# Sturm counts by signs of minors, and leaf sweeps that begin while the tridiagonal matrix is turned

## What was changed

The second bisection counts by signs of leading minors: a step multiplies the last minor by the next diagonal term and adds the one before it times the negated squared coupling, for both ends in one instruction. Every fifth row starts a new group by a division by the minor before. At the end signs of neighbours are compared, over the full width, and the changes are summed. The instructions that turn the matrix become a stage with late sweep slots between them, with no fixed delay ahead of the late sweeps. ScalarE does the roots of a late sweep, then two groups of reflector copies, and so on. The new buffers' allocations and the old form of the turning, whose instructions are the same, are left out below.

```diff
+                if call == 2:
+                    ch.wait()
+                    ch.mark(TS(NC[:, 0, :], nE2[:, 0:HALF_N], -COUPLED, None, ALU.min))
+                    ch.mark(TS(NC[:, 1, 1:HALF_N], nE2[:, HALF_N + 1:N][:, ::-1], -COUPLED, None, ALU.min))
...
+                def minors(tried):
+
+                    Q = Qs[:, 0:N * tried].rearrange("p (g i k) -> p g i k", g=2, k=tried)
+                    flat = Qs[:, 0:N * tried].rearrange("p (b r) -> p b r", b=N // MINORS)
+                    flags = FL[:, 0:N // MINORS * (MINORS + 1) * tried].rearrange("p (b r) -> p b r", b=N // MINORS)
+                    here, ahead = flags[:, :, tried:(MINORS + 1) * tried], flags[:, :, 0:MINORS * tried]
+                    by_q = mt[:, 0, :, 0:tried]
+                    by_e = mt[:, 1, :, 0:tried], mt[:, 2, :, 0:tried]
+                    over, held = mr[:, 0, :, 0:tried], mr[:, 1, :, 0:tried]
+                    both = mt[:, 1:3, 0, 0:tried]
+
+                    def coupling(i):
+                        return NC[:, :, i].unsqueeze(2).broadcast_to([P, 2, tried])
+
+                    for g, rows in ((0, a[:, 0:HALF_N]), (1, a[:, HALF_N:N][:, ::-1])):
+                        ch.mark(TT(Q[:, g], by_shift(rows, HALF_N, tried), by_row(sg[:, 0:tried], HALF_N, tried), ALU.subtract))
+                        yield
+                    ch.mark(dve.memset(flags[:, :, 0:tried], 0.0))
+                    for i in range(1, HALF_N):
+                        begins, after_begin, more = i % MINORS == 0, i % MINORS == 1, i + 1 < HALF_N
+                        ch.wait()
+                        ch.mark(TT(by_q, Q[:, :, i, :], Q[:, :, i - 1, :], ALU.mult))
+                        if begins:
+                            ch.mark(dve.reciprocal(over, Q[:, :, i - 1, :]))
+                        elif more:
+                            ch.mark(TT(by_e[(i + 1) % 2], Q[:, :, i - 1, :], coupling(i + 1), ALU.mult))
+                        yield
+                        ch.wait(back=1 if begins or more else 0)
+                        ch.mark(TT(Q[:, :, i, :], by_q, coupling(i) if after_begin else by_e[i % 2], ALU.add))
+                        if begins:
+                            ch.wait(back=1)
+                            ch.mark(TS(held, over, 1e30, -1e30, ALU.min, ALU.max))
+                            yield
+
+                            ch.wait()
+                            ch.mark(TT(Q[:, :, i, :], Q[:, :, i, :], held, ALU.mult))
+                        yield
+                    ch.wait()
+                    ch.mark(TT(both, Q[:, 0, HALF_N - 2:HALF_N, :], Q[:, 1, HALF_N - 2:HALF_N, :], ALU.mult))
+                    yield
+                    ch.wait()
+                    ch.mark(STT(out=Q[:, 0, HALF_N - 1, :], in0=both[:, 0, :], scalar=nE2[:, HALF_N:HALF_N + 1],
+                                in1=both[:, 1, :], op0=ALU.mult, op1=ALU.add))
+                    yield
+                    ch.wait()
+                    ch.mark(TS(here, flat, 0.0, None, ALU.is_lt))
+                    yield
+                    middle_ = FL[:, (N // 2 // MINORS * (MINORS + 1) - 1) * tried:N // 2 // MINORS * (MINORS + 1) * tried]
+                    last_ = FL[:, (N // MINORS * (MINORS + 1) - 1) * tried:N // MINORS * (MINORS + 1) * tried]
+                    ch.wait()
+                    ch.mark(TT(middle_, middle_, last_, ALU.not_equal))
+                    yield
+                    ch.wait()
+                    ch.mark(TT(flat, here, ahead, ALU.not_equal))
+                    yield
+                    ch.wait()
+                    ch.mark(dve.tensor_reduce(cnt[:, 0:tried], shifted(Qs, N, tried).rearrange("p i k -> p k i"), AX, ALU.add))
+                    yield
+                    ch.wait()
+
+                counted_by = counts if call == 1 else minors
...
-                yield from counts(TRIED_FIRST)
+                yield from counted_by(TRIED_FIRST)
...
-                yield from counts(TRIED)
+                yield from counted_by(TRIED)
...
+            def matrix_turned():
+
+                ch.mark(dve.tensor_copy(TR[0:1, N + 1:N + 1 + STEPS], SG[0:1, :]))
+                yield
+                ch.mark(TT(TR[0:1, 1:1 + STEPS], SB[0:1, :], SB[0:1, :], ALU.mult))
+                ch.mark(dve.tensor_copy(TR[0:1, 2 * N - 1:2 * N], x_(STEPS, 1)))
+                yield
+
+                dve.wait_ge(s_A, STEPS)
+                ch.mark(dve.tensor_copy(TR[0:1, N - 1:N], A1[0:1, 0:1]))
+
+                dve.wait_ge(s_end, 1)
+                ch.mark(dve.tensor_copy(TR[0:1, 0:1], bank[3][0:1, 16:17]))
+                ch.wait(back=3)
+                ch.mark(TT(TR[0:1, 1:1 + STEPS], TR[0:1, 1:1 + STEPS], xy[0:1, :], ALU.mult))
+                yield
+                ch.wait()
+                TS(TR[0:1, 0:N], TR[0:1, 0:N], 1.0, None, ALU.add).then_inc(s_T, 1)
+
+                X = F[:, 3:3 + 3 * STEPS].rearrange("p (k g) -> p k g", g=3)[0:N, :, 0]
+                ch.mark(TT(V[0:N, :], X, SB[0:N, :], ALU.mult))
+                yield
+                ch.wait()
+                TT(V[0:N, :], ident[0:N, 1:N - 1][:, ::-1], V[0:N, :], ALU.subtract).then_inc(s_V, 1)
+                for _ in range(5):
+                    yield
+
+                dve.wait_ge(s_T, 2)
+                ch.mark(dve.tensor_copy(T[:, :], bank[3][:, 0:2 * N + 1]))
+                for _ in range(3):
+                    yield
+                VV = bank[2][0:STEPS, 0:STEPS]
+
+                dve.wait_ge(s_G, 1)
+                ch.mark(TT(VL[0:STEPS, :], VV, ident[0:STEPS, 0:STEPS], ALU.mult))
+                yield
+                ch.wait()
+                ch.mark(dve.tensor_reduce(dg[0:STEPS, 0:1], VL[0:STEPS, :], AX, ALU.add))
+                yield
+                ch.wait()
+                ch.mark(dve.reciprocal(dg[0:STEPS, 1:2], dg[0:STEPS, 0:1]))
+                yield
+                ch.wait()
+                ch.mark(TS(dg[0:STEPS, 2:3], dg[0:STEPS, 1:2], -2.0, None, ALU.mult))
+                yield
+                ch.wait()
+                STT(out=PW[0:STEPS, 0, :], in0=VV, scalar=dg[0:STEPS, 2:3], in1=above[0:STEPS, 0:STEPS],
+                    op0=ALU.mult, op1=ALU.mult).then_inc(s_L, 1)
...
             def late_sweeps():
 
-                for j in range(LATE_FROM):
-                    yield
                 for j in range((STEPS - SWEEP_AT) * SLOTS, SWEEPS * 2 * SLOTS):
                     sweep_part(j)
                     yield
...
+            run(matrix_turned(), sweeps)
             run(bisect(ch, 2, N, a, e, an, bank[2][:, 0:1]), sweeps)
             for _ in sweeps:
                 pass
...
-            for j in range(FACTORS):
+
+            def power(j):
+
                 act.wait_ge(s_pw, j + 3)
                 if j < FACTORS - 1:
                     act.activation(WT[0:STEPS, :], bank[6][0:STEPS, 0:N], ACT.Copy)
@@ -1836,13 +1925,17 @@
                 else:
                     act.activation(WT[0:STEPS, :], bank[6][0:STEPS, 0:N][:, ::-1], ACT.Copy,
                                    scale=dg[0:STEPS, 2:3]).then_inc(s_pc, 1)
-            act.wait_ge(s_pw, FACTORS + 3)
-            act.activation(QT[0:N, :], bank[5][0:N, 0:N], ACT.Copy).then_inc(s_Q, 1)
 
             for s in range((STEPS - SWEEP_AT) // 2, SWEEPS):
                 leaf_sign(s)
                 leaf_root(s)
                 leaf_entries(s)
+                late = s - (STEPS - SWEEP_AT) // 2
+                for j in range(2 * late, min(2 * late + 2, FACTORS)):
+                    power(j)
+                if late == FACTORS // 2:
+                    act.wait_ge(s_pw, FACTORS + 3)
+                    act.activation(QT[0:N, :], bank[5][0:N, 0:N], ACT.Copy).then_inc(s_Q, 1)
```

More of the change, by code:

```diff
@@ L37 @@
 LATE = ("Lk", "X2")
-LATE_FROM = 52
 SWEEPS = 48
@@ L44 @@
 RUN = 15
+HALF_N = N // 2
+MINORS = 5
+COUPLED = 1e-13
 RUNS = N // RUN
@@ L200, in gnn_block @@
         Qs = sb("Qs", P, N * TRIED_MOST)
+        FL = sb("FL", P, N // MINORS * (MINORS + 1) * TRIED_MOST)
+        NC = sb("NC", P, 2, HALF_N)
+        mt = sb("mt", P, 3, 2, TRIED_MOST)
+        mr = sb("mr", P, 2, 2, TRIED_MOST)
         Qu = sb("Qu", P, LEAF * TRIED_LAST)
```

## The computation

```python
h = jnp.maximum(_layernorm(x, axis=-1), 0.0)          # x: 128 x 120 x 512
Ln = dinv[:, None] * (jnp.diag(degv) - A) * dinv[None, :]   # A = adj: 120 x 120
_, U = jnp.linalg.eigh(Ln)
agg = jnp.einsum('vn,bvd->bnd', U, h)
out = jax.nn.relu(agg @ W1 + b1) @ W2 + b2
... # non-local block: 1x1 convolutions, max-pools, softmax, batch norm
z = w_y + out
return x + jnp.einsum('nv,bvd->bnd', U, z) + z
```

## Where the time went without the edit

| | |
|---|---|
| median of 3 runs | 701.38 us (701.04 to 701.53) |
| profiled execution | 700.8 us, span 699.0 us |
| VectorE busy | 630.2 us, 90% of the span |
| TensorE, ScalarE, GpSimd busy | 400.2, 247.9, 283.0 us |
| share of VectorE in the chain that ended last | 64% |

### One profiled run, no edit

One profiled execution on the slowest core, in us unless ns is written; L12 is line 12 of the kernel. 1 busy time (PEld: TensorE's weight loads), 2 busy tenths in 40 slices (PEclk: granted clock), 3 DMA queues, 4 the chain that ended last, 5 costly groups with the idle time before them and its releaser, 6 DMA issues.

```text
span 699.0 us, 13951 instructions; the slowest of 8 cores (696.5 to 699.0 us)
## 1 busy us (share of the span) xinstructions
PE 400.2 (57%) x2444; PEld 320.5 (46%) x2444; DVE 630.2 (90%) x4706; ACT 247.9 (35%) x965; POOL 283.0 (40%) x1166
## 2 busy tenths in 40 slices
PE   4999776766555443332235000003765599999995
PEld 3887665655444333221124000002643477777774
DVE  6778999999999999999997999999989588888883
ACT  1222211333333433333322122002993155455542
POOL 1665555666665555555530001000433044444441
PEclk9999999999999999999999999999995599999997
DMA  5000000000000000000000000000230012111221
GB/s 96 1 2 2 0 2 0 3 1 1 3 2 1 2 1 3 1 1 2 2 0 1 0 1 3 12 0 29 72 103 12 0 30 57 57 58 57 62 72 38
DMA packets 9404, 13.87 MB, mean 20 GB/s; under 512 B 2666, under 2 KB 3298, under 8 KB 9315
## 3 DMA queue, kind: packets, MB, share of 16 engines
q1 hardware_dynamic: 9315, 12.97, 6.8%
HBM read 9.03 MB, written 3.93 MB: 19 GB/s over the span
## 4 chain that ended last, share of the span: by engine, by line
DVE 64%; PE 26%; issue 6%; ACT 2%; POOL 1%; DMA 1%; POOLq 0%; DVEq 0%; SPq 0%; ACTq 0%
PE bank L2342 10%; DVE yv L1180 3%; DVE bank L1171 2%; DVE F L1213 2%; DVE Qs L567 2%; DVE Qs L572 2%; DVE rq L558 2%; DVE bank L1164 2%; DVE bank L1201 2%; PE bank L2407 2%; DVE rq L564 2%; DVE q L1218 2%; DVE qg L1232 2%; DVE lf L951 2%; PE bank L2173 2%
## 5 line engine op out<-in xcount | busy, mean ns | idle before, releaser
L2198 PE MATMUL bank<-F,yv 119*119 119x2 f32 (+58 forms) x236 | 42.8, 250 | 103.9 <-DVE yv L1180 102.2
L1805 ACT ACTIVATE sq<-bank 119x1 f32<-119x1 f32 (+58 forms) x118 | 19.5, 165 | 228.6 <-PE bank L2190 228.6
L2198 PEld LDWEIGHTS bank<-F,yv 119*119 119x119 f32 (+58 forms) x236 | 32.6, 192 | 125.0 <-DVE yv L1180 125.0
L2173 PE MATMUL bank<-C,F 118*118 118x118 f32 (+58 forms) x236 | 53.4, 322 | 40.3 <-DVE F L1208 39.7
L2097 POOL TENSOR_TENSOR prn<-pr,rsum 128x512 f32<-128x512 f32 x32 | 33.2, 1057 | 55.8 <-DVE rsum L1715 55.8
L2173 PEld LDWEIGHTS bank<-C,F 118*118 118x118 f32 (+58 forms) x236 | 32.2, 191 | 50.0 <-DVE F L1208 48.6
L2181 PE MATMUL bank<-C,F 118*118 118x118 f32 (+58 forms) x236 | 51.4, 313 | 0.0
L2004 POOL TENSOR_TENSOR colp<-LQ,RPS 118x1 f32<-118x1 f32 (+58 forms) x117 | 21.9, 187 | 71.7 <-ACT RPS L1767 71.6
L2194 PE MATMUL bank<-F,LQ 119*119 119x1 f32 (+58 forms) x236 | 40.5, 240 | 0.0
L2211 PE MATMUL bank<-C,cols 118*118 118x1 f32 (+58 forms) x234 | 40.3, 240 | 0.1
L1775 ACT ACTIVATE RXS<-bank,qg 118x118 f32<-118x118 f32 (+58 forms) x118 | 35.5, 301 | 12.5 <-DVE qg L1232 11.4
(11 more groups left out here) (572 smaller groups left out, 1718.0 us busy)
## 6 DMA issues: line engine op xcount, KB each, us to landing
xin<-in_x_dram SPq DMA_DIRECT2D x16, 240.0 KB, 3.0
xres<-in_x_dram SPq DMA_DIRECT2D x16, 240.0 KB, 3.0
out_dram<-res SPq DMA_DIRECT2D x16, 240.0 KB, 2.6
w_sb<-in_L_gnn_W_dram SPq DMA_DIRECT2D x2, 256.0 KB
C<-consts_dram SPq DMA_DIRECT2D x1, 326.0 KB, 4.2
gwb<-in_L_gnn_g_w_dram SPq DMA_DIRECT2D x1, 60.0 KB
thb<-in_L_gnn_th_w_dram SPq DMA_DIRECT2D x1, 60.0 KB
phb<-in_L_gnn_ph_w_dram SPq DMA_DIRECT2D x1, 60.0 KB
```

The lines of the kernel that those rows point to most:

```text
L2173: mm(bank[0][0:n, 0:n], spread(F[0:n, 3 * k + 4:3 * k + 5], n), ident[0:n, 0:n], start=True, stop=True).then_inc(s_row, 1)
L2198: mm(bank[4][0:m, k:k + 129:128], spread(yv[0:m, k:k + 1], m), F[0:m, 3 * k + 2:3 * k + 4], start=True, stop=True).then_inc(s_dy, 1)
```

## A guess before measuring

VectorE alone was taken to set the time where the change acts. Terms 4.3 - 1.3 + 15.3 - 7.7 - 4.5 + 5 + 1.2 summed to 12.3 us saved: 689.0 us, range 684.0 to 695.0.

## On the chip

Change in run time: -1.5%.

| | before | after |
|---|---|---|
| median | 701.39 us (701.04 to 701.53, 4 runs) | 690.65 us (690.02 to 691.02, 4 runs) |
| profiled execution, span | 700.8 us, 699.0 us | 691.02 us, 689.2 us |
| VectorE busy | 630.2 us | 622.4 us |

The ratio is 0.9847, with a 95% interval of 0.983 to 0.9864: 10.7 us less. Lines of the page after: busy time with the number of instructions, and the shares of the chain that ended last.

The account below looks back on a forecast made before the run.

Parts of the forecast that it names:

- The counts themselves: Second bisection on VectorE: shorter steps save 15.3 us, restarts give back 7.7, full-width comparison and small products 4.5.
- The gaps: Second bisection on VectorE: dependent new steps leave gaps that late sweeps can fill, estimated at 5 us.
- The wait: Late sweeps' first denominator: alternating ScalarE's copies removes 4.32 us idle; waiting for the transposed power's copy adds 1.3 us.
- the prediction's terms for this part: Late sweeps' start: old wait gone 4.3 us, new wait 1.3 us, sixteen slots run during the turning 1.2 us.
- The end: Layer norm and first products start from leaf signs, which move forward too, so nearly all of 12.3 us stays.
- The way to a slower kernel: Two ScalarE copy groups ahead of each root hold VectorE's first four late denominators 4.5 us each: 706 us; slower 0.05.

## Review

### Why the prediction was right about the time and wrong about the counts

The time was forecast at 689.0 us, 12.3 us less, and 690.65 us were measured, 10.7 us less, with the direction and the place (VectorE in the second bisection) as said. The terms under the sum were not all sized right. That the total came this near is in part luck: the counts by themselves were put 3.5 us too high and the gaps 2.3 us too low, and these two misses pull against each other.

**The main cause.** The counts by minors are a chain in which an instruction must wait for the one before: it starts 0.22 us after that one, where an instruction that needn't wait starts after 0.11. The late sweeps' small instructions, which belong to another chain, fit in these waits. Without late sweeps (and without the last three sweeps beside the reduction), the two ways of counting take 675.22 us (pivots) and 675.67 us (minors). With all sweeps, and with the turning of the tridiagonal matrix, the sweeps' start and ScalarE's order left as before, they take 701.28 and 690.01 us. So 11.3 us are gained where the sweeps are present, and nothing where they are not. Of this 7.3 us come from cheaper sweeps: nine at 1.14 us net each and not 1.95, which is what remains of the late sweeps' price when the wait of 4.32 us and the earlier start of the turning are taken out. Another 4.3 us come from that wait, which goes, and half a microsecond is lost by the counts themselves.

**The counts themselves: the step that failed.** The prediction had 15.3 us saved by shorter steps, 7.7 given back by restarts (the division that begins a new group in each fifth step) and 4.5 by full-width work and small products, 3.1 us net. The two kernels without late sweeps show no gain: the one with minors takes 0.45 us more, and in its trace the eigenvector factors begin 0.86 us later. The saving of 0.13 us per step held at 16 shifts (0.58 to 0.45 us) but was also used at 10, where a step goes from 0.53 to only 0.43 us. A restart was put at 0.35 us. It takes 0.48 us at 16 shifts, 32 elements, where the next instruction starts only 0.26 us after its reciprocal, and 0.40 us at 10 shifts, 20 elements. Steps and restarts together save 4.1 us and not 7.6; what lies around the steps costs 5.0 us and not 4.5.

**The gaps: right mechanism, too small.** The prediction gave 5 us to sweep slots in the gaps of the dependent steps. It is 7.3 us, and it is the largest term and not a side one.

**The wait: right size, wrong owner.** Before, the late sweeps' first denominator on VectorE waited 4.32 us for ScalarE, which did all its reflector copies ahead of the first late root. The prediction had this wait go and one of about 1.3 us come, and both happened; the new one is 1.11 us. With the counts by pivots put back and the rest of the change kept, the kernel gains 4.55 us, near the 4.2 that the prediction's terms for this part add up to (4.3 - 1.3 + 1.2). But the prediction put the wait's end down to the alternation of roots and copies alone. With minors it goes also when all copies stand ahead of the sweeps: the first late denominator then comes at 383.12, after the copies have ended at 381.87, as the sweeps' fixed delay lasts longer in the new count. So the gains of the two parts don't add: 4.55 us for the early start and the alternation, 11.27 us for the minors, but 10.74 us for both. Beside minors, no gain from the early start and the alternation is measured (690.65 us with them, 690.01 us without, and the ranges of their runs overlap).

**The end.** That nearly all of it stays to the end held: the factors begin 9.93 us earlier, the graph block 9.91, and the span is 9.8 us shorter.

**The way to a slower kernel** was that the copies hold back the first four late denominators by 4.5 us each, 18 us, to 706 us (on top of 689.0 us that is 707, or 706 without the new wait). It didn't happen: in the whole change two groups of copies end 2.72 us before the next sweep's sign has its input, as a sweep spans 6.6 us in the new count. Nor does it with the counts by pivots, where a sweep spans 5.1 us: there ScalarE still waits 1.25 us or more for VectorE behind two groups of copies.

### What to carry to other kernels

Where an engine runs two chains that don't depend on each other, count what each one leaves open for the other: a form with fewer, but dependent, instructions can be worth nothing alone and much beside other work. Price such a change with its neighbours in and with them out, since the two kernels without late sweeps told here what the sum of step times did not. Before a wait is moved away by a new order of work on another engine, look whether the rest of the change already moves its reader behind it.

### What the runs showed of the hardware

Two small VectorE instructions with no dependence start 0.10 us apart at 20 elements and 0.11 at 32, though each is shown for 0.18 or 0.19 us; one that needs the result of the one ahead starts 0.21 to 0.23 us after it. The Trainium skill's page "Vector Engine (DVE) Microarchitecture Reference", section 5.2, has about 75 ns an instruction and 1.04 ns a column, which gives, as an estimate, 0.096 and 0.108 us: the trace agrees for products that don't wait. In the Trainium skill's page "VectorE: DVE Perf Modes", section "The DRAIN you can't avoid", eight copies take the same with a semaphore after each and with one only at the end. Here, at 20 and 32 elements, the start-to-start distance doubles where an instruction waits for the last one's result, and for this kernel the measurement decides.

A reciprocal of 20 elements lets the next instruction, a sum, start after 0.19 us and one of 32 after 0.26, about 6 ns for each further element, (0.26 - 0.19) / 12; a product of 32 elements lets the next one start after 0.11 us. In the counts by pivots two reciprocals stand one behind the other: the second starts 0.12 to 0.13 us after the first at 10 elements and 0.16 at 16, but the multiply-add behind the second starts 0.12 to 0.13 us after it at either size. So the hold is not a matter of size alone. And putting both ends into one reciprocal, as a restart does, saves little here: 0.26 us for one of 32 elements, against 0.16 and 0.13 for two of 16.
